# GpSimd makes half of the low parts of one weight block in a two-layer graph network

## What was changed

GpSimd subtracts the second half of block 5, as two 128x512 instructions that follow the roots of layer one's second layer norm. VectorE subtracts the first half, at the old place, after it has waited for GpSimd's two.

```diff
@@ gpsimd
             rsqrt("ln1")
+            pool.wait_ge(sem("hi_cut"), GNN1 + 1)
+            for h in range(2):
+                a = slice(1024 + h * 512, 1024 + (h + 1) * 512)
+                pool.tensor_tensor(w_lo[GNN1 % SLOTS][:, a], raw[:, raw_index(GNN1) % RAWS, a],
+                                   f32(w_hi[GNN1 % SLOTS][:, a]), ALU.subtract).then_inc(sem("gnn1_rest"), 1)
             rsqrt("ln2")
@@ vector
-            low_block(5)
+            dve.wait_ge(sem("gnn1_rest"), 2)
+            dve.wait_ge(sem("hi_cut"), GNN1 + 1)
+            dve.tensor_tensor(w_lo[GNN1 % SLOTS][:, 0:1024], raw[:, raw_index(GNN1) % RAWS, 0:1024],
+                              f32(w_hi[GNN1 % SLOTS][:, 0:1024]), ALU.subtract).then_inc(sem("raw_used"), 1)
             for tt in range(NT):
                 dve.wait_ge(sem("ffn0_out"), tt + 1)
```

## The program it belongs to

```python
xn = _layernorm(x, axis=-1)
x = x + _L0_gnn_ref(xn, edge_index, ...) + _L0_mix_ref(xn[None], ...)[0]
x = x + _L0_ffn_ref(_layernorm(x, axis=-1)[None], ...)[0]      # 8 experts, top 1
xn = _layernorm(x, axis=-1)
x = x + _L1_gnn_ref(xn, edge_index, edge_weight, L1_gnn_weight, L1_gnn_bias) + _L1_mix_ref(xn[None], ...)[0]
x = x + _L1_ffn_ref(x[None], ...)[0]                           # 64 experts, top 2, and a shared one

def _L1_gnn_ref(input, edge_index, edge_vals, weight, bias):
    support = jnp.matmul(input, weight)
    messages = support[src] * edge_vals[:, None]
    output = jax.ops.segment_sum(messages, dst, num_segments=input.shape[0])
    return output + bias
```

## Where the time went without the edit

| | us |
|---|---|
| time, median of 3 (lowest, highest) | 264.18 (264.02, 264.40) |
| time of the profiled execution | 263.5 |
| its span in the trace | 261.7 |
| TensorE busy | 256.2 (98%) |
| VectorE busy | 209.7 (80%) |
| ScalarE busy | 137.8 (53%) |
| GpSimd busy | 17.7 (7%) |
| VectorE's rests of whole blocks, 128x2048, 28 times | 63.8, mean 2.286 each |
| VectorE's 128x512 rest from two SBUF operands (L1522), 16 times | 11.1, mean 0.692 each |

### Profiler output for the unedited kernel

How to read it: one execution, slowest core, us unless ns; L and a number is a source line. 1 busy time by engine, 2 the same in 40 slices (tenths; PEclk the granted TensorE clock), 3 DMA queues, 4 the chain that set the end, 5 groups by cost and what they waited for, 6 DMA issues and landing times.

```text
span 261.7 us, 4305 instructions
## 1 busy us (share of the span) xinstructions
PE 256.2 (98%) x1564; PEld 222.3 (85%) x1564; DVE 209.7 (80%) x405; ACT 137.8 (53%) x214; POOL 17.7 (7%) x29
## 2 busy tenths in 40 slices
PE   7999999999999999999999999999999999999995
PEld 6999888887676799997878989989898998989873
DVE  5979799999899699868788999996766868685244
ACT  6587746767434347586145985444455544462032
POOL 3100000000200028000040000000000000000010
PEclk9999999999999999999999999999999999999999
DMA  5999331004444259604401635884464640000002
GB/s 133 362 336 379 145 111 49 0 3 160 151 133 140 100 183 347 194 23 160 160 0 28 285 123 210 323 321 160 160 218 149 274 138 23 0 0 0 3 0 81
DMA packets 7819, 37.72 MB, mean 144 GB/s; under 512 B 1592, under 2 KB 1848, under 8 KB 3836
## 3 DMA queue, kind: packets, MB, share of 16 engines
q1 hardware_dynamic: 7660, 37.49, 40.0%
q10 hardware_dynamic: 144, 0.03, 0.1%
HBM read 36.99 MB, written 0.52 MB: 143 GB/s over the span
## 4 chain that ended last, share of the span: by engine, by line
PE 86%; DVE 9%; issue 1%; ACT 1%; DMA 1%; POOL 0%; DVEq 0%
PE bank L426 21%; PE bank L427 20%; PE bank L428 20%; PE bank L492 5%; PE bank L444 4%; PE bank L433 3%; PE bank L435 3%; PE bank L491 3%; DVE w_lo L1240 2%; PE bank L469 2%; DVE wide_lo L1232 1%; PE bank L504 1%; DMA edge_i<-edges 1%; PE bank L949 1%; PE bank L937 1%
## 5 line engine op out<-in xcount | busy, mean ns | idle before, releaser
L1240 DVE TENSOR_TENSOR w_lo<-raw,w_hi 128x2048 fp32r<-128x2048 f32 x28 | 63.8, 2286 | 12.1 <-ACT w_hi L980 12.1
L980 ACT ACTIVATE w_hi<-raw 128x2048 fp32r<-128x2048 f32 x30 | 57.2, 1915 | 18.3 <-PE bank L428 18.3
L426 PE MATMUL bank<-xT_hi,w_hi 128*128 128x256 f32 x176 | 50.6, 287 | 0.0
L428 PE MATMUL bank<-xT_hi,w_lo 128*128 128x256 f32 x176 | 49.6, 282 | 0.0
L427 PE MATMUL bank<-xT_lo,w_hi 128*128 128x256 f32 x176 | 49.6, 282 | 0.0
L426 PEld LDWEIGHTS bank<-xT_hi,w_hi 128*128 128x128 f32 x176 | 33.6, 191 | 0.7 <-DVE w_lo L1240 0.3
L427 PEld LDWEIGHTS bank<-xT_lo,w_hi 128*128 128x128 f32 x176 | 33.6, 191 | 0.4
L428 PEld LDWEIGHTS bank<-xT_hi,w_lo 128*128 128x128 f32 x176 | 33.6, 191 | 0.0
L426 PE MATMUL bank<-w_hi,wide_hi 128*128 128x512 f32 x80 | 31.9, 398 | 0.0
L428 PE MATMUL bank<-w_hi,wide_lo 128*128 128x512 f32 x80 | 31.6, 395 | 0.0
L427 PE MATMUL bank<-w_lo,wide_hi 128*128 128x512 f32 x80 | 31.6, 395 | 0.0
(11 more groups left out here) (338 smaller groups left out, 545.6 us busy)
## 6 DMA issues: line engine op xcount, KB each, us to landing
raw<-stream SPq DMA_DIRECT2D x31, 1024.0 KB, 4.8
raw<-stream SPq DMA_DIRECT2D x8, 256.0 KB, 6.2
xs<-x SPq DMA_DIRECT2D x2, 256.0 KB, 5.3
rows<-rows SPq DMA_DIRECT2D x1, 512.0 KB, 10.3
b2s<-b SPq DMA_DIRECT2D x1, 512.0 KB, 8.8
rows<-rows SPq DMA_DIRECT2D x1, 256.0 KB, 5.0
out<-xs SPq DMA_DIRECT2D x1, 256.0 KB, 2.2
out<-xs SPq DMA_DIRECT2D x2, 128.0 KB, 2.1
```

Source lines behind the costliest of these rows:

```text
L426: pe.matmul(o, a_hi, b_hi, start=first, stop=False)
L428: return pe.matmul(o, a_lo, b_hi, start=False, stop=last)
L980: act.activation(w_hi[i % SLOTS][:, :], raw[:, r % RAWS, :], ACT.Copy).then_inc(sem("hi_cut"), 1)
L1240: dve.tensor_tensor(w_lo[i % SLOTS][:, :], raw[:, raw_index(i) % RAWS, :], f32(w_hi[i % SLOTS][:, :]), ALU.subtract).then_inc(sem("raw_use ...
```

## A guess before measuring

From 71.50 us VectorE was taken as the chain, with TensorE busy nearly throughout behind it. Collision +1.6 us less 0.1 us saved gave +1.5 us, 265.7 us; range 264.4 to 266.8 us, chance of slower 0.82.

## On the chip

New time over old: 1.0035, so close to no change.

The changed kernel takes 264.79 us (median of 14 runs, 264.52 to 265.41) against 263.95 us before on the same chips: ratio 1.0035, 95% interval 1.0026 to 1.0044, so 0.7 to 1.2 us slower. The profiled execution took 264.72 us, with a span of 262.9 us (before 263.5 and 261.7 us). TensorE is granted its full clock in both.

What follows compares the result with a forecast made beforehand.

Steps and rivals of the forecast that it cites:

- That half of the subtraction saves about 0.1 us, because the residual behind it waits for TensorE: Layer two's graph-weight subtraction at 80.26 us: halving frees VectorE at about 81.5 us, but TensorE ends at 82.45 us; -0.1 us.
- That the added instructions collide with VectorE's from 71.5 us on, one engine being shut out until the other's instruction ends: From second normalization toward gate: GpSimd's two 1.30 us instructions fall into 71.5 to 77 us; one engine holds the port.
- That both must read two operands from SBUF for it: Condition for the collision at the SBUF memory port: both engines' instructions read two SBUF operands; no size of its own.
- That 0.8 to 1 us of GpSimd's 2.6 us hide, and 1.6 us are lost: From 71.5 us: some hides behind VectorE's router steps and PSUM reads; about 1.6 us pushes normalization or subtractions, gate and TensorE.
- That nothing behind has slack for the delay: Behind the gate: TensorE is busy nearly throughout, so the delay of about 1.6 us is not absorbed.
- The way to be wrong, that GpSimd only uses the gaps that VectorE leaves: GpSimd's port use from 71.5 us delays nothing; the 0.1 us gain remains, 264.1 us; no separate chance given.

## Review

### Why the prediction was right, and which of its sizes was off

The main cause: GpSimd's two new instructions shut out two VectorE instructions on the path that TensorE waits for, by 0.94 and 0.28 us, and the 1.06 us that VectorE saves later ends in 1.01 us of waiting for TensorE. With the same two instructions moved to a stretch where VectorE reads PSUM, the kernel took 264.08 us against 263.77 us before (ratio 1.0005, interval 0.9994 to 1.0015), and the stretch from the normalization to the residual was 0.10 us shorter than before, where in the changed kernel it was 1.13 us longer.

*That half of the subtraction saves about 0.1 us, because the residual behind it waits for TensorE.* Right. With that half left out and nothing put on GpSimd the stretch shrank by 0.10 us, and the time stayed (ratio 0.9995, interval 0.9984 to 1.0005).

*That the added instructions collide with VectorE's from 71.5 us on, one engine being shut out until the other's instruction ends.* Right. With GpSimd's work left as it was and VectorE's subtraction made whole again, the loss stayed (ratio 1.0048, interval 1.0029 to 1.0066). With GpSimd's start moved behind the normalization, VectorE's long subtraction and the one behind it were recorded at 2.79 and 1.77 us instead of 2.28 and 0.69 us, and GpSimd's second at 3.34 us instead of 1.29 us: strict turns. The Trainium skill states this rule in "SBUF — State Buffer", section "Who interferes with whom": whoever issues first has the shared ports for the whole instruction. The traces here agree, with those lengths.

*That both must read two operands from SBUF for it.* Too narrow. The largest part, 0.94 us, fell on the normalization, which reads one tensor and two columns of scalars. The prediction counted it among the instructions that are pushed, but its own condition didn't cover it. The kernel before already showed such a collision, in its timelines of GpSimd and VectorE:

```profile
98.71 1.30 POOL L397 TENSOR_TENSOR base<-xs,rows 128x512 f32<-128x512 f32 x1
99.98 1.84 POOL L397 TENSOR_TENSOR base<-base,rows 128x512 f32<-128x512 f32 x1
...
99.83 0.81 DVE L1563 TENSOR_SCALAR sel<-iota,pcol 128x1024 f16<-128x1024 f32 x1
```

GpSimd's add, 1.30 us long beside VectorE instructions that read PSUM, took 1.84 us when it was started 0.15 us behind a VectorE `TENSOR_SCALAR` that reads one SBUF tensor and two columns of scalars. It ended at 101.82 us, so it ran from 100.52 us, 0.12 us before that one's end. The same section of the Trainium skill names `tensor_scalar` among the operations that can run in a two-port mode and then contend with GpSimd. The trace bears it out in part: the normalization takes 0.55 us from SBUF, and a `TENSOR_SCALAR` of the same size from PSUM 0.68 us (at 29.53 us in the kernel before), while two-operand subtractions of that size take 0.69 us with both operands in SBUF and 0.68 us with one in PSUM. That it is the mode that makes it collide, no run here shows.

*That 0.8 to 1 us of GpSimd's 2.6 us hide, and 1.6 us are lost.* This is the term that was mis-sized. GpSimd was busy for 2.69 us (71.46 to 74.15 us), VectorE lost 1.22 us, and 1.47 us hid. The small router steps, between the normalization's end at 73.02 us and the long subtraction's start at 73.73 us, account for 0.71 us of it, near the forecast; they passed during GpSimd's second instruction without a delay. The other 0.76 us the forecast left out: 0.07 us before the normalization was started, the 0.55 us in which it ran while GpSimd's first ended and its second began, and 0.14 us at the end of the second, when the long subtraction already ran. So the sum was +1.1 us in the trace instead of +1.5 us, and +0.84 us in the medians, whose interval of 0.7 to 1.2 us holds both measured values.

*That nothing behind has slack for the delay.* Right: GpSimd's instructions at 96 and 255 us started 1.17 and 1.15 us later than in the kernel before.

*The way to be wrong, that GpSimd only uses the gaps that VectorE leaves.* It didn't happen. GpSimd's first instruction stands right behind the root that also releases the normalization, and started at 71.46 us, 0.07 us ahead of it; the normalization then took 1.49 us instead of 0.55 us.

Not tried: a GpSimd instruction that only writes SBUF, which would show whether the reads alone collide.

### What to carry to other kernels

An idle engine is not a free one. Before work is moved to GpSimd, lay its time over VectorE's list, and put it where VectorE reads PSUM, as here, where the same work then cost nothing (264.08 us against 263.77 us, a difference within the noise); and see that the other end of the change, the shorter instruction, isn't followed by a wait for a third engine (here 1.01 us of waiting for TensorE). A collision of this kind showed in no list of VectorE's waits: look for instructions whose length differs from that of their twins, and subtract.

### What the runs showed that was not expected

A collision can cost more when one of its parts is avoided; the prediction had no term for this. With GpSimd held back until the normalization had passed, the stretch grew by 1.49 us instead of 1.13 us, because its second instruction queued behind VectorE's long subtraction, and then went ahead of the next one, which it held for 1.08 us (1.77 instead of 0.69 us). That is 0.51 us on the long subtraction and 1.08 us on the next one, less the 0.10 us saved. In the changed kernel and in this run the engine that was shut out began about 0.14 to 0.26 us before the other's recorded end.
